# Key product of a self-attention stage from split fp32r parts with the rows stationary, turned afterwards; mask, bound and probabilities in one buffer

## The diff under test

The key product is now made like the values: the rows `xn`, split into a high and a low fp32r part, are stationary, and a high and low part of m streams through in 512 columns, twelve matmuls per tile (step `gn`). The product is then in rows, so ScalarE copies it to `xn` and four identity turns (`turn_keys`, step `g`) turn it. In a round these turns stand behind the first of the four sums, and own scores and values stand behind the second sum. The high part of the rows is now taken straight from PSUM, ahead of the copy to `xnT`; the low part is made in the middle of the softmax's masking instead of after it. m is split at the start: ScalarE makes `scores_high`, VectorE `scores_low`. The mask is loaded into one of two buffers of probabilities, and bound, masked scores and exponentials all stay in it; before there were one mask buffer, one bound buffer and one of probabilities. GpSimd makes the bounds after `send`, no longer ahead of it. `uu` now shares its place with `gT`, and in the tail ScalarE splits the first experts' weights in another order; the filler ahead of the last ranks has 8 turns instead of 20. Not shown are the declarations of the buffers and semaphores.

```diff
@@ -85,15 +85,15 @@
             yield "p", r - 1, n
-        for kind, t in (("logit", r - 3), ("xn", r - 2), ("qr", r), ("rank", r - 3), ("g", r - 2), ("s", r - 2),
+        for kind, t in (("logit", r - 3), ("xn", r - 2), ("qr", r), ("rank", r - 3), ("gn", r - 2), ("g", r - 2), ("s", r - 2),
                         ("u", r - 2), ("pt", r - 2), ("out", r - 2), ("xq", r + 1), ("rest0", r + 1),
                         ("rest1", r + 1), ("xr", r - 2)):
             if 0 <= t < TILES:
                 yield kind, t, 0
     for n in range(NBLK):
         yield "p", LAST, n
-    for kind, t in (("logit", LAST - 2), ("xn", LAST - 1), ("rank", LAST - 2), ("g", LAST - 1), ("s", LAST - 1),
-                    ("u", LAST - 1), ("pt", LAST - 1), ("xn", LAST), ("out", LAST - 1), ("g", LAST),
+    for kind, t in (("logit", LAST - 2), ("xn", LAST - 1), ("rank", LAST - 2), ("gn", LAST - 1), ("g", LAST - 1), ("s", LAST - 1),
+                    ("u", LAST - 1), ("pt", LAST - 1), ("xn", LAST), ("out", LAST - 1), ("gn", LAST), ("g", LAST),
                     ("s", LAST), ("pt", LAST), ("u", LAST), ("xr", LAST - 1), ("out", LAST),
...
@@ -106,7 +106,7 @@
         return t == LAST - 1
-    return n % 2 == 0 if kind in ("wq", "wk", "m") else kind not in ("vo", "out", "qr", "logit", "rank")
+    return n % 2 == 0 if kind in ("wq", "wk") else kind not in ("m", "vo", "out", "qr", "logit", "rank")
 
...
@@ -300,22 +306,20 @@
 
-        scores_w = view(0, KC, D)
+        scores_low = [scores_low0[:, 0, :], scores_low0[:, 1, :], scores_low0[:, 2, :], scores_low3[:]]
         values_low = [values_low1[:], values_low2[:, 0, :], values_low2[:, 1, :], values_low0[:]]
         xn = arena[:, 4096:4608]
         xnT = view(4608, KC, P)
         gT = view(5120, KC, P)
-        uu = arena[:, 5632:6144]
+        uu = arena[:, 5120:5632]
         xr = [arena[:, 6144 + i * D:6144 + (i + 1) * D] for i in range(2)]
         xrT = view(7168, KC, P)
         raw_v, raw_out = [view(4096 + i * WBLK, KC, D) for i in range(2)]
         pr, prT = own_space[:, 0:P], own_space[:, P:2 * P]
         rw_sb = own_space[:, 2 * P:].rearrange("p (k e) -> p k e", k=KC)
 
-        mask_sb = arena[:, 8192:8192 + T].bitcast(I32)
-        bound = arena[:, 9793:9793 + T]
-        prob = arena[:, 11394:11394 + T]
-        prob_by_row = prob[:, 0:T - T_REST].rearrange("q (b p c) -> q b c p", p=P, c=BLK // P)
+        prob = [arena[:, 8192 + i * T:8192 + (i + 1) * T] for i in range(2)]
+        prob_by_row = [both[:, 0:T - T_REST].rearrange("q (b p c) -> q b c p", p=P, c=BLK // P) for both in prob]
 
...
@@ -513,9 +518,9 @@
             def load_mask(p):
-                if p >= 1:
-                    sp.wait_ge(bound_ready, p)
-                sp.dma_start(mask_sb, mask[p * P:(p + 1) * P, :]).then_inc(mask_in, 16)
+                if p >= 2:
+                    sp.wait_ge(filled, filled_at("p", p - 2, NBLK - 1))
+                sp.dma_start(prob[p % 2].bitcast(I32), mask[p * P:(p + 1) * P, :]).then_inc(mask_in[p % 2], 16)
 
...
@@ -544,13 +549,13 @@
             sp.dma_start(res[:, 2 * D:3 * D], x[2 * P:3 * P, :]).then_inc(x2_in, 16)
-            load_mask(2)
             sp.wait_ge(filled, filled_at("vo", 0, KC - 1))
             load_ctx(0, 1)
             load_ctx(0, 2)
 
             for r in range(1, TILES):
                 if runs(r + 1):
+                    load_mask(r + 1)
                     for blk in range(NBLK - 1):
...
@@ -614,11 +617,10 @@
 
-                pool.wait_ge(mask_in, p * 16 + 16)
-                if p >= 1:
-                    wait_copied(pool, "qr", p - 1)
+                pool.wait_ge(mask_in[p % 2], p // 2 * 16 + 16)
                 carry_pool_waits(pool, own)
-                pool.tensor_scalar(bound, mask_sb, 0, MASKED - LIMIT, ALU.is_equal, ALU.mult).then_inc(bound_ready, 1)
+                pool.tensor_scalar(prob[p % 2], prob[p % 2].bitcast(I32), 0, MASKED - LIMIT, ALU.is_equal, ALU.mult
+                                   ).then_inc(bound_ready, 1)
 
...
@@ -655,10 +657,10 @@
                 add_bias(r)
+                if runs(r - 3):
+                    send(r - 3)
                 if runs(r + 1):
                     bounds(r + 1)
-                if runs(r - 3):
-                    send(r - 3)
             rows = Steps(pool, row_steps)
...
@@ -858,15 +860,22 @@
 
+                pe.wait_ge(xn_high, t + 1)
+                o = open_fill("gn", t)
+                for k in range(KC):
+                    pe.matmul(o, xn_parts[:, 0, k, :], scores_high[:, k, :], start=(k == 0), stop=False)
+                    pe.matmul(o, xn_parts[:, 0, k, :], scores_low[k], start=False, stop=False)
+                pe.wait_ge(xn_split, t + 1)
+                for k in range(KC):
+                    mm = pe.matmul(o, xn_parts[:, 1, k, :], scores_high[:, k, :], start=False, stop=(k == KC - 1))
+                mm.then_inc(filled, 1)
+
+            def turn_keys(t):
+                wait_copied(pe, "gn", t)
+                turn_rows("g", t, xn)
+
+            def own_scores(t):
                 wait_copied(pe, "xn", t)
-                o = open_fill("g", t)
-                for hc in range(KC):
-                    for k in range(KC):
-                        mm = pe.matmul(o[:, hc * P:(hc + 1) * P], scores_w[:, k, hc * P:(hc + 1) * P], xnT[:, k, :],
-                                       start=(k == 0), stop=(k == KC - 1))
-                mm.then_inc(filled, 1)
-
-            def own_scores(t):
                 wait_copied(pe, "g", t)
...
@@ -876,7 +885,6 @@
             def values(t, rows=range(KC)):
-                pe.wait_ge(xn_split, t + 1)
                 o = open_fill("u", t)
...
@@ -983,10 +991,11 @@
                 if runs(r - 2):
+                    turn_keys(r - 2)
+                sums(r - 1, PV_ORDER[1])
+                if runs(r - 2):
                     own_scores(r - 2)
                     values(r - 2)
-                sums(r - 1, PV_ORDER[1])
-                if runs(r - 2):
                     turn_own_probs(r - 2)
...
@@ -1007,6 +1016,7 @@
             keys(LAST - 1)
+            turn_keys(LAST - 1)
             own_scores(LAST - 1)
...
@@ -1014,8 +1024,10 @@
             values(LAST, range(1))
+            turn_keys(LAST)
+            values(LAST, range(1, 2))
             own_scores(LAST)
-            values(LAST, range(1, KC - 1))
+            values(LAST, range(2, KC - 1))
             turn_own_probs(LAST)
...
@@ -1026,7 +1038,7 @@
             ranks(LAST - 1)
-            keep_busy(20, open_fill("rank", LAST))
+            keep_busy(8, open_fill("rank", LAST))
             ranks(LAST)
...
@@ -1198,10 +1210,10 @@
 
-                wait_copied(act, "xn", t)
+                act.wait_ge(filled, filled_at("xn", t))
                 if t >= 1:
                     act.wait_ge(filled, filled_at("u", t - 1))
-                act.copy(xn_parts[:, 0, :, :], xnT).then_inc(xn_high, 1)
+                act.copy(xn_parts[:, 0, :, :], by_chunk(bank(bank_at("xn", t)))).then_inc(xn_high, 1)
 
...
@@ -1224,8 +1236,9 @@
             act.dma_start(rw_sb, w_router.rearrange("p (k e) -> p k e", k=KC)).then_inc(rw_in, 16)
-            for n in range(0, KC, 2):
-                copy_fill("m", 0, scores_w[:, n, :], n)
+            for n in range(KC):
+                act.wait_ge(filled, filled_at("m", 0, n))
+                act.copy(scores_high[:, n, :], bank(bank_at("m", 0, n))).then_inc(m_high, 1)
             copy_query(0)
...
@@ -1240,12 +1253,13 @@
                 if runs(r - 2):
+                    high_xn(r - 2)
                     copy_fill("xn", r - 2, xnT, shown=by_chunk)
-                    high_xn(r - 2)
                 if runs(r - 3):
                     gate_exp(r - 3)
                 exps(r)
                 if runs(r - 2):
+                    copy_fill("gn", r - 2, xn)
                     copy_fill("g", r - 2, gT, shown=by_chunk)
...
@@ -1260,23 +1274,25 @@
             gate_exp(LAST - 2)
-            for j in range(2):
-                split_high(STATIC[0], j)
+            split_high(STATIC[0], 0)
+            high_xn(LAST - 1)
             copy_fill("xn", LAST - 1, xnT, shown=by_chunk)
-            high_xn(LAST - 1)
+            copy_fill("gn", LAST - 1, xn)
             copy_fill("g", LAST - 1, gT, shown=by_chunk)
             own_exps(LAST - 1)
             copy_fill("u", LAST - 1, uu)
             copy_fill("pt", LAST - 1, prT, shown=lambda o: o[:, 0:P])
             act.wait_ge(pv_block, NBLK * TILES)
+            high_xn(LAST)
             copy_fill("xn", LAST, xnT, shown=by_chunk)
-            high_xn(LAST)
-            split_high(STATIC[0], 2)
+            split_high(STATIC[0], 1)
+            copy_fill("gn", LAST, xn)
             copy_fill("g", LAST, gT, shown=by_chunk)
             own_exps(LAST)
             copy_fill("u", LAST, uu)
             copy_fill("xr", LAST - 1, xrT, shown=by_chunk)
-            split_high(STATIC[0], 3)
+            for j in range(2, 4):
+                split_high(STATIC[0], j)
```

(41 more changed lines are left out.)

## The program it belongs to

```python
def _L0_xattn_ref(q, k, v, mask, gamma, beta):
    logits = jnp.einsum('bsd,btd->bst', q, k) / jnp.sqrt(d_k)
    logits = jnp.where(mask == 0, NEG, logits)
    attn = jax.nn.softmax(logits, axis=-1)
    x = jnp.einsum('bst,btd->bsd', attn, v)
    mu, var = ...
    return (x - mu) * jax.lax.rsqrt(var + EPS) * gamma + beta

def _L0_attn_ref(x, W_qkv, W_out):
    y = jnp.einsum('bsh,oh->bso', x, W_qkv).reshape(*x.shape, 3)
    q, k, v = (y[..., 0], y[..., 1], y[..., 2])
    attn = jax.nn.softmax(jnp.einsum('bqh,bkh->bqk', q, k) * scale, axis=-1)
    return jnp.einsum('bsh,oh->bso', jnp.einsum('bqk,bkh->bqh', attn, v), W_out)

x = x + _L0_xattn_ref(_layernorm(x), ctx_1024, ctx_1024, mask, gamma, beta)
x = x + _L0_attn_ref(_layernorm(x), W_qkv, W_out)
x = x + _L0_ffn_ref(_layernorm(x), router_w, expert_w1, expert_w2)
```

## Where the time went without the edit

| | |
|---|---|
| median of 3 runs | 765.82 us (765.58 to 766.48) |
| the profiled execution's own time | 766.63 us |
| its span | 765.0 us |
| TensorE (PE) busy | 738.1 us, 96% |
| VectorE (DVE) busy | 435.7 us, 57% |
| ScalarE (ACT) busy | 310.8 us, 41% |
| GpSimd (POOL) busy | 156.6 us, 20% |
| TensorE busy between 120 and 305 us | 184.3 of 185 us, granted clock 1.00 |
| TensorE busy between 305 and 356 us (the tail) | 47.7 of 51 us, granted clock 0.97 |
| TensorE busy between 356 and 765 us (the experts) | 395.3 of 409 us |

### One profiled run, no edit

The page is one execution under the profiler, slowest core; times in us unless marked ns, Lnnn a source line. Parts: engine busy times, 40 slices in busy tenths (PEclk is TensorE's granted clock), DMA queues, the critical chain, the costliest instruction groups (busy, mean ns, idle before and its releaser), DMA issues.

```text
span 765.0 us, 12374 instructions
## 1 busy us (share of the span) xinstructions
PE 738.1 (96%) x4786; PEld 558.7 (73%) x4786; DVE 435.7 (57%) x1003; ACT 310.8 (41%) x520; POOL 156.6 (20%) x162
## 2 busy tenths in 40 slices
PE   7899999999999999999999999999999999999993
PEld 4344454555545454579999999999998998888882
DVE  3323547776767664768875455555556655656521
ACT  2131212121223221344555555555565566565620
POOL 2131230504132300124410300310211230120201
PEclk9999999999999999999999999999999999999997
DMA  9999999999999999920545635655656566575402
GB/s 318 406 419 416 395 403 414 406 414 402 419 401 418 404 416 391 352 88 12 203 146 197 162 132 193 181 193 171 194 192 191 196 221 198 200 233 191 111 1 28
DMA packets 36477, 199.40 MB, mean 261 GB/s; under 512 B 4716, under 2 KB 5372, under 8 KB 15680
## 3 DMA queue, kind: packets, MB, share of 16 engines
q1 hardware_dynamic: 29912, 186.74, 63.7%
q0 software_dynamic: 4704, 9.14, 6.5%
q10 hardware_dynamic: 1800, 2.70, 1.1%
HBM read 188.19 MB, written 10.37 MB: 260 GB/s over the span
## 4 chain that ended last, share of the span: by engine, by line
PE 87%; DVE 4%; DMA 4%; issue 1%; SPq 1%; ACT 1%; POOL 0%; POOLq 0%
PE ps L850 12%; PE ps L809 10%; PE ps L1074 8%; PE ps L1076 8%; PE ps L1075 8%; PE ps L1096 4%; PE ps L1098 4%; PE ps L1097 4%; PE ps L865 4%; PE ps L1105 4%; PE ps L1106 4%; PE ps L1107 4%; DMA arena<-in_w_qkv 4%; PE ps L777 2%; DVE low_a L1519 2%; PE ps L784 2%
## 5 line engine op out<-in xcount | busy, mean ns | idle before, releaser
L481 POOL TENSOR_TENSOR small<-small 128x1 f32<-128x1 f32 x64 | 24.7, 386 | 554.3 <-DVE yb_space L1688 196.2
L1076 PE MATMUL ps<-xT,low_a 128*128 128x288 f32 (+5 forms) x384 | 110.1, 287 | 0.0
L1289 ACT ACTIVATE hid<-ps 128x288 f32<-128x288 f32 (+5 forms) x128 | 50.6, 396 | 145.0 <-PE ps L1076 141.1
L1657 DVE TENSOR_TENSOR h_ring<-hid,h_ring 128x288 fp32r<-128x288 f32 (+5 forms) x128 | 55.6, 435 | 85.1 <-ACT h_ring L1294 82.1
L850 PE MATMUL ps<-arena 128*64 128x512 f32 (+1 forms) x416 | 95.4, 599 | 0.8 <-DVE arena L1416 0.8
L1519 DVE TENSOR_TENSOR low_a<-w_raw_a,high_b 128x2048 fp32r<-128x2048 f32 x32 | 73.2, 2292 | 37.8 <-ACT high_b L1214 36.5
L809 PE MATMUL ps<-arena 128*64 128x512 f32 x384 | 86.3, 599 | 0.2 <-ACT arena L1161 0.2
L1154 ACT COPY arena<-ps 128x512 f32<-128x512 f32 (+2 forms) x90 | 42.3, 525 | 102.5 <-PE ps L784 62.7
L1074 PE MATMUL ps<-xT,high_b 128*128 128x288 f32 (+5 forms) x256 | 74.8, 292 | 0.0
L1075 PE MATMUL ps<-xT,high_b 128*128 128x288 f32 (+5 forms) x256 | 73.3, 286 | 0.0
L1076 PEld LDWEIGHTS ps<-xT,low_a 128*128 128x128 f32 x384 | 72.4, 189 | 0.0
(11 more groups left out here) (217 smaller groups left out, 1637.8 us busy)
## 6 DMA issues: line engine op xcount, KB each, us to landing
arena<-in_ctx_turned SPq DMA_DIRECT2D x48, 1024.0 KB
arena<-in_ctx SPq DMA_DIRECT2D x48, 1024.0 KB, 18.3
w_raw_a<-in_w SPq DMA_DIRECT2D x48, 1024.0 KB, 5.0
w_raw_b<-in_w SPq DMA_DIRECT2D x16, 1024.0 KB, 4.9
arena<-in_mask SPq DMA_DIRECT2D x8, 800.5 KB, 21.2
tokens_x<-arena SPq DMA_DIRECT2D x11, 256.0 KB
arena<-in_w_qkv SPq DMA_DIRECT2D x8, 256.0 KB, 5.2
out<-res SPq DMA_DIRECT2D x8, 256.0 KB
```

What stands on the lines that cost most here:

```text
L1076: mm = pe.matmul(o, w_low[2 * f][:, cols], high[:, k, 0:w.width], start=False, stop=(k == KC - 1))
L1289: nc.scalar.activation(hid[:, c % 2, 0:w.width], bank(c % UP_BANKS)[:, 0:w.width], ACT.Gelu).then_inc(gelu_done, 1)
L1657: dve.tensor_tensor(h_ring[:, c % RING, 1, 0:w.width], hid[:, c % 2, 0:w.width], h_ring[:, c % RING, 0, 0:w.width].bitcast(F32), ALU.subtr ...
```

## On the chip

The edit cost 0.89% of the run time.

| | before | after |
|---|---|---|
| median of 7 | 765.82 us | 773.46 us |
| ratio to before | | 1.0089, interval 1.0070 to 1.0107 |
| the same two kernels on a second chip | 764.65 us | 771.32 us, ratio 1.0074 (1.0047 to 1.0101) |
| and on a third | 766.32 us | 771.82 us, ratio 1.0088 (1.0068 to 1.0108) |
| profiled execution, span | 766.63 us, 765.0 us | 775.76 us, 774.0 us |

The kernel became slower by 0.7 to 0.9%, 6 to 7 us. One of the seven executions of after, 831.77 us at a mean granted clock of 0.846, was disturbed and is left out of the ratio. The other six lie between 769.67 and 775.76 us, and the profiled one is the slowest of them, so its trace shows more than the median lost.

What follows compares the result with a forecast made beforehand. The prediction took TensorE to set the end, with ScalarE and VectorE mostly waiting for it. It summed 765.8 + 1.5 for the rounds - 0.05, the tail coming out even, to about 767.2 us, range 764.4 to 769.0 us.

Steps and rivals of the forecast that it cites:

- the price of the new product: Key product: twelve matmuls at 2.97 us plus four turns at 0.59, instead of 3.67 us; saves 0.1 us per tile.
- the copy behind the exponentials: In each of six rounds, TensorE waits some 0.35 us for ScalarE's copy: +0.25 us each, +1.5 us.
- the two tail tiles: Last two tiles, nothing else filling the copies: +0.5 us for the last but one, about +1.2 us for the last.
- the shorter filler gives back up to 1.75 us: Ahead of the last ranks, eight turns instead of twenty save up to 1.75 us, so the tail comes out even.
- the rest counts zero: Mask buffers, in-place bounds and earlier row split take VectorE and GpSimd time off the chain: zero us.
- a slowed VectorE: Worse case: bounds, now later in the round, slow VectorE ahead of the softmax; no size or chance of its own.

## Afterwards

### Why the prediction was wrong

The prediction was 767.2 us (764.4 to 769.0), 1.4 us slower. It came out 6 to 7 us slower, above the range.

**The main cause.** On two chips where both kernels were timed side by side the kernel after is 6.2 us slower in the mean (771.7 against 765.5 us). The largest part is the new key product, with the copy that its turns must wait for: with everything undone but it and the steps moved with it, the kernel was still 4.0 us slower (ratio 1.0052, 1.0034 to 1.0069). The mask part alone cost 1.5 us (ratio 1.0020, 1.0003 to 1.0037). Putting only the twenty filler turns back gave 2.2 us (ratio 1.0059, 1.0038 to 1.0081, against 1.0088, 1.0068 to 1.0108; on another chip 1.0039, 1.0023 to 1.0055). The three shares were measured one by one and sum to 7.7 us, more than the whole; their intervals are wide enough for that, and they need not be independent.

By another cut, half of the loss is TensorE's path and half is its clock. Span times mean granted clock, an estimate of the time at full clock of which only differences are read, grew from 757.7 to 760.7 us. The rest of the span grew from 6.2 to 9.4 us, as the mean granted clock fell from 0.992 to 0.988. By the same estimate the product alone is 2.7 us of path and 1.0 us of clock, the mask part alone 0.8 us of each, and the shorter filler nearly all clock, 2.0 us.

**Right: the price of the new product.** Twelve fp32r matmuls at 2.97 us, read from the values of the kernel before, in place of 3.67 us. In the trace of after the product ran from 212.84 to 215.81 us, 2.97 us.

**Right: the copy behind the exponentials.** The prediction said that the copy ends when the exponentials let it, that TensorE waits 0.35 us and that a round grows by 0.25 us. The wait is 0.35 us in the trace, and an undisturbed round takes 36.65 us instead of 36.45. Cheaper work brought nothing, because the copy between the product and its turns stands behind the exponentials in ScalarE's order: the exponentials ended at 216.72 us, the copy at 217.18, and the turns began at 217.24.

**Right: the two tail tiles.** Forecast +1.7 us from two copies, turns and the bank that the values' first row waits for; measured +1.5 us (24.34 against 25.83 us from the key product of the last tile but one to the turns for the last tile's router, and 25.8 to 25.9 us in all eight traces with the new product).

**Wrong: that the shorter filler gives back up to 1.75 us and makes the tail come out even.** This is the step that failed, and with it the sum's silence on the clock. Filler are turns whose result nobody uses; the last ranks stand behind them and need the experts' picks from VectorE. The credit was read from 20 turns that ran until 349.4 us while the picks were there at 347.6. But these turns ran for the most part at a granted clock of 0.50 and took 3.69 us. At full clock the same 20 turns took 2.38 us, and the last ranks then started 5.27 us behind the turns for the last router (345.52 to 350.79). With eight turns and full clock up to there it was 5.22 us, as TensorE idled 1.09 us of it, waiting for the picks. So eight turns were worth 0.05 us, not 1.75. Without the credit the prediction's own terms are 1.5 us for the rounds and 1.7 us for the two last tiles, 3.2 us, and the full-clock estimate grew by 3.0 us. That these agree so well is in part luck, as the mask part, counted as zero and worth 0.8 us of path by itself, is in the 3.0. The other 3.2 us are clock, for which the sum had no term.

What the shorter filler changes is how long the clock is low. In all six traces with eight turns the tail had a low stretch (granted clock 0.50) of 6.8 to 10.2 us. Of the five with twenty, three had none, one had 3.4 us and one 6.8. From the last router's turns to the first expert matmul the way took 12.48 us before, 14.47, 14.13 and 12.83 us after, and 10.92 us with the new tail, twenty turns and no low stretch; the 16 matmuls in it that bring in the last rows took 4.13, then 7.07, 6.96 and 5.67, then 4.15 us. When the low stretch does come, more filler does not help: with twenty turns and 6.8 us of it the way took 14.01 us, against 12.83 with eight turns and a stretch as long. In the kernel before, the same cut changed nothing (ratio 0.9996, 0.9981 to 1.0012; mean clock 0.9915 against 0.9913). Why only the new tail is hurt stays open. Ahead of the fall of the clock, from its first copy on, it has five waits of 0.67 to 0.72 us, where before had three (0.68, 0.78 and 0.39 us). But five such waits, of 0.68 to 0.81 us, also stand in the two traces of the new tail that have no low stretch, so the waits alone do not bring it.

The Trainium skill, page "TensorE: Matmul & The Clock Gate", section "Why this matters for your kernels", warns against idle gaps of TensorE between bursts of matmuls. The trace differs, and it decides: in the kernel before, the clock fell at 345 us with no gap longer than 0.39 us in the 15 us ahead.

**Wrong: that the rest counts zero.** Three small things were left out.

- The rest rows of the context (the last 65 of the 1,601) are asked for by ScalarE behind the copy of the values. Own scores and values moved behind the second sum, so the request went out later. In all eight traces with the new product TensorE waited for these rows, up to 1.33 us in one round and 0.15 to 0.7 us in others; in the three traces with the old product it did not.
- The mask was asked for one round ahead instead of two, and the bounds moved behind the sends. In the round of tile 3 they ran ten microseconds later than before (from 147.46 instead of 137.27 us on), over a norm of VectorE that the copy of the own probabilities, or the turns of the next rows, wait for. A one-column step took 4.04 us instead of 0.16, and TensorE waited 2.46 us in the profiled execution, 1.38 and 0.99 us in two others. With the copy put ahead of that norm a step still took 3.58 us and TensorE did not wait for it. With the mask part undone the wait was gone. The prediction had named a slowed VectorE as a way to be worse, ahead of the softmax and not of this copy, and priced it at nothing.
- Behind the 2.46 us wait the granted clock was 0.50 for 3.4 us, and the sums there took 4.23 us instead of 3.65. A wait of 2.17 us in the kernel with the mask part alone was not followed by a low stretch, so that the wait brought it is not shown.

For the hold-up the Trainium skill, page "GPSIMD Engine Reference", section "Specifications", says that GpSimd shares its SBUF interfaces with VectorE and that they contend when a VectorE instruction runs in a 2-port mode or has two SBUF inputs. The trace agrees that VectorE is held up under GpSimd's bounds. Which instruction starts it is not settled: in the next round of after the same steps ran under bounds from 183.12 to 188.78 us in 0.15 to 0.23 us each.

**The range.** Its upper end, 769.0 us, held neither the waits that differ between executions nor the clock. The profiled execution of before had one low stretch in the tail, so the clock was there to be read; the prediction took the durations and not the level they ran at.

### What to carry to other kernels

Before crediting time to shortened filler, read the granted clock over it: a filler read at half clock looks longer than it is at full clock (3.69 against 2.38 us here), and in this tail a shorter one went with longer stretches at half clock. When a product must be turned afterwards, price the copy between the two by the order of the engine that makes it, and look at what else that engine issues behind the steps that move. A load that loses a round of lead, or an off-path pass of GpSimd moved later, should be checked against every VectorE step that it can then fall on.

### What the runs showed of the hardware

- The low stretches of TensorE's clock differ between executions of one program, in number and length. In eleven profiled executions, of eight kernels, the tail had none (3), one of 3.4 us (1), or one of 6.8 to 10.2 us (7). Four had another of 3.4 us between 305 and 313 us. Twenty turns wholly at 0.50 took 4.51 us against 2.38 at full clock, and the 16 matmuls, for the most part at 0.50, 7.07 against 4.13.
- The clock fell without a long pause of TensorE. In the kernel before it was busy 8.76 of the 10 us ahead of 345 us, no wait there was longer than 0.39 us, and then 0.66 was granted from 345 to 350 us. What ran last ahead of the fall were products of 8 columns.
- In each of the eleven traces a VectorE step of one or two columns took 2.1 to 5.6 us under a GpSimd pass over 1,601 columns, 4.04 us in the trace of after. In the kernel before it was a step of two columns (5.58 us, at 137.82 us), and nothing waited for it.
- With no work left for TensorE, the clock was at 0.50 for the last 7 to 11 us of every trace. The mean granted clock of an execution includes this stretch, though it costs nothing.
